# Graph layers and a top-k FFN on one core: selection by 16-bit halves, a quarter of the edge rows stored from another stage, statistics aggregated later

## What was changed

Four parts. (1) In the node stage the statistics of the gathered rows stay as they come from the statistics instruction and are turned into mean and variance once in 28 pairs, by five instructions. (2) In the third edge layer, every fourth tile is no longer stored to `edge_out`, but scattered to `out` by GpSimd from where it was computed; the selection stage scatters the other 147, through a ring of 7 in place of 14. (3) The weights are mapped to integers of the same order, cut in an upper and a lower half of 16 bits, and searched in 8 rounds each as floats; the search for the number has 8 rounds as before, by the same new loop. (4) The first 24 eights are taken in turn from the even and the odd columns, the 25th from all. Beside these, `ox` is cleared by GpSimd and not by VectorE, and the lower halves of the FFN weights are made at the start of the last stage.

```diff
 def statistics_dst(k):
+    if k.at(U) == 0:
+        alone(dve, xc_done, k.turn(U) * 3)
     dve.wait_ge(XD_LD[k.at(7)], 32 * (k.turn(7) + 1))
     for s in range(2):
-        last = v_.bn_stats(stats_dst[:, k.at(2), s, :], xd[:, k.at(7), s, :])
+        last = v_.bn_stats(raw_dst[:, k.at(U) * 2 + s, :], xd[:, k.at(7), s, :])
 def aggregate_dst(k):
-    alone(dve, xs_done, k.n + 1)
-    for s in range(2):
-        last = v_.bn_aggr(mv_turn[:, k.at(U), s, :], stats_dst[:, k.at(2), s, :])
+    if k.at(U) == U - 1 or isinstance(k.n, int) and k.n == PAIRS - 1:
+        ... five tensor operations on 2 * 28 raw groups at once ...
 def store_edge(v):
-    sp.wait_ge(fin3_done, v.n + 1)
-    sp.dma_start(edge_out3[v.n], x2[:, v.at(U), :]).then_inc(OUT_ST[v.at(RING)], 16)
+    if v.at(RING) != RING - 1:
+        sp.wait_ge(fin3_done, v.n + 1)
+        sp.dma_start(edge_out3[v.n], x2[:, v.at(U), :]).then_inc(OUT_ST[v.at(RING)], 16)
+def put(t):                                             # GpSimd, third edge layer
+    pool.wait_ge(fin3_done, t + 1)
+    g.indirect_dma_start(out=out, out_offset=bass.IndirectOffsetOnAxis(ap=emit_i[:, t:t + 1], axis=0),
+                         in_=x2[:, t % U, :], in_offset=None, bounds_check=N - 1,
+                         oob_is_err=False).then_inc(OUT_ST[t % RING], 16)
-for t in range(ET + 18):
+for t in range(ET + 24):
     if t < ET:
         fetch(2, t)
+    if t >= 24 and (t - 24) % RING == RING - 1:
+        put(t - 24)
     q = (t - 17) // 4
     if t >= 17 and t % 4 == 1 and q < ET // 4:
         ...
-XO = 14
-MIDDLE = 126
+XO = 7
+STORED = [t for t in range(ET) if t % RING != RING - 1]
+MIDDLE = 120
+g.memset(ox[:, :, :, :], 0.0)                           # GpSimd; on VectorE before
-    (16 rounds, each: cand, 3 for as_float, 3 comparisons with w_all, matmul, enough, 3 copy_predicated)
+def search(found, first, lowest, values, compare, advance, target, scratch, rounds):
+    ...
+    with dve.Fori(0, rounds) as b:
+        step = b * 3 + count[0]
+        for k in range(3):
+            last = v_.tensor_scalar(scratch[k], values, tried[:, k:k + 1], 0.0, compare, ALU.add,
+                                    accum_out=cnt[:, k:k + 1])
+        last.then_inc(c_cnt, 1)
+        v_.tensor_scalar(ahead[:, :], ..., found[:, 0:1], None, ALU.add).then_inc(c_step, 1)
+        alone(dve, c_step, step + 1)
+        alone(dve, c_tot, b + (first + 1))
+        v_.tensor_scalar(flags[:, :], bank[6][:, 0:3], target, 0.0, advance, ALU.add,
+                         accum_out=digit[:, 0:1]).then_inc(c_ready, 1)
+        alone(dve, c_ready, b + (first + 1))
+        v_.scalar_tensor_tensor(out=tried[:, :], ...).then_inc(c_step, 1)
+        v_.scalar_tensor_tensor(out=found[:, :], ...).then_inc(c_step, 1)
+        alone(dve, c_step, step + 3)
+search(found_u, 0, 0.0, upper[:, :], ALU.is_ge, ALU.is_ge, float(K_SEL), plenty, 8)
+...
+search(found_l, 8, 1.0, lower[:, :], ALU.is_ge, ALU.is_ge, float(K_SEL), plenty, 8)
+...
+search(upto, 17, 0.0, equal_no[:, :], ALU.is_le, ALU.is_lt, need[:, 0:1], ..., NUMBER_DIGITS)
-with dve.Fori(0, BASE) as t:
-    v_.max(top8[:, :], keys[:, :]).then_inc(c_take, 1)
-    alone(dve, c_take, t * 2 + 1)
-    v_.tensor_copy(lists[:, bass.ds(t * 8, 8)], top8[:, :])
-    v_.match_replace(keys[:, :], top8[:, :], keys[:, :], 0.0).then_inc(c_take, 1)
-    alone(dve, c_take, t * 2 + 2)
+halves = (slice(0, CAND, 2), slice(1, CAND, 2))
+for t in range(BASE // 2):
+    for h in range(2):
+        if t:
+            dve.wait_ge(c_take, t * 4 - 1 + h)
+        o = (t * 2 + h) * 8
+        v_.max(lists[:, o:o + 8], keys[:, halves[h]]).then_inc(c_take, 1)
+    for h in range(2):
+        dve.wait_ge(c_take, t * 4 + 1 + h)
+        o = (t * 2 + h) * 8
+        v_.match_replace(keys[:, halves[h]], lists[:, o:o + 8], keys[:, halves[h]], 0.0).then_inc(c_take, 1)
+... the 25th eight from keys[:, :] ...
-v_.memset(ox[:, :, :, :], 0.0)
-v_.tensor_tensor(f1_lo[:, :, :], f1_in[:, :, :], f1_hi[:, :, :].bitcast(F32), ALU.subtract)
-v_.tensor_tensor(f2_lo[:, :, :], f2_in[:, :, :], f2_hi[:, :, :].bitcast(F32), ALU.subtract)
 # start of the last stage, VectorE (and TensorE waits for f_low before the first turn)
+v_.tensor_tensor(f1_lo[:, :, :], f1_in[:, :, :], f1_hi[:, :, :].bitcast(F32), ALU.subtract).then_inc(f_low, 1)
+v_.tensor_tensor(f2_lo[:, :, :], f2_in[:, :, :], f2_hi[:, :, :].bitcast(F32), ALU.subtract).then_inc(f_low, 1)
```

More of the change, by code:

```diff
@@ L331, in gnn_ffn @@
         xd = ring("xd", [P, 7, 2, D])
-        stats_dst = ring("stats_dst", [P, 2, 2, 6])
-        mv_turn = ring("mv_turn", [P, U, 2, 2])
+        raw_dst = ring("raw_dst", [P, 2 * U, 6])
+        apart, square, spreads = (ring(k, [P, 2 * U]) for k in ("apart", "square", "spreads"))
         n_last = zeros
@@ L363, in gnn_ffn @@
             "n_ld", "n_step", "n_turned", "n_root", "n_ready", "n_st"))
-        n_line, xs_done, xm_done, xc_done = (sem(k) for k in ("n_line", "xs_done", "xm_done", "xc_done"))
+        n_line, xs_done, xc_done = (sem(k) for k in ("n_line", "xs_done", "xc_done"))
         rs_flat, shift_flat, dot_flat = (a[:, :, :].rearrange("p n k -> p (n k)") for a in (rs_all, shift_all, dot_all))
@@ L814, in aggregate_dst @@
-                    alone(dve, xs_done, k.n + 1)
-                    for s in range(2):
-                        last = v_.bn_aggr(mv_turn[:, k.at(U), s, :], stats_dst[:, k.at(2), s, :])
[L817 to L826, removed]
+                    if k.at(U) == U - 1 or isinstance(k.n, int) and k.n == PAIRS - 1:
+                        n = (k.at(U) + 1) * 2
+                        first, done = (k.n - k.at(U)) * 4, k.turn(U) * 3
+                        dve.wait_ge(xs_done, k.n + 1)
+                        v_.tensor_tensor(apart[:, 0:n], raw_dst[:, 0:n, 1], raw_dst[:, 0:n, 4], ALU.subtract)
+                        v_.tensor_tensor(spreads[:, 0:n], raw_dst[:, 0:n, 2], raw_dst[:, 0:n, 5], ALU.add).then_inc(xc_done, 1)
+                        alone(dve, xc_done, done + 1)
+                        v_.scalar_tensor_tensor(out=square[:, 0:n], in0=apart[:, 0:n], scalar=D / 4.0, in1=apart[:, 0:n],
+                                                op0=ALU.mult, op1=ALU.mult).then_inc(xc_done, 1)
+                        alone(dve, xc_done, done + 2)
+                        v_.tensor_tensor(mv_dst_flat[:, bass.ds(first, 2 * n)].rearrange("p (t c) -> p t c", c=2)[:, :, 0],
+                                         raw_dst[:, 0:n, 1], raw_dst[:, 0:n, 4], ALU.add)
+                        v_.tensor_tensor(mv_dst_flat[:, bass.ds(first, 2 * n)].rearrange("p (t c) -> p t c", c=2)[:, :, 1],
+                                         spreads[:, 0:n], square[:, 0:n], ALU.add).then_inc(xc_done, 1)
@@ L882, in _ @@
                 v_.tensor_tensor(n_tab[T, :, :, 0].bitcast(F32), n_inv[T, :, :], n_half[T, :, :], ALU.mult).then_inc(n_ready, 1)
-                more = [*stages, (statistics_dst, HOOK, PAIRS - NP), (aggregate_dst, HOOK + 1, PAIRS - NP),
-                        (keep_dst, HOOK + 1, PAIRS - NP)]
+                more = [*stages, (statistics_dst, HOOK, PAIRS - NP), (aggregate_dst, HOOK, PAIRS - NP)]
                 plain(HOOK, HOOK + U, NP, more, U)
@@ L1003, in _ @@
                 last_visit(sp, [(load_own(2), 0), (load_x, 3), (store_edge, 22)], 22)
-                for s in range(RING):
+                for s in range(RING - 1):
                     sp.wait_ge(OUT_ST[s], 16 * ROUNDS)
@@ L1052, in _ @@
                                         ALU.pow).then_inc(pow3_done, 1)
+                pool.wait_ge(OUT_ST[RING - 1], 16 * ROUNDS)
             @block.tensor
@@ L1152, in _ @@
                 inv_src, inv_dst = got_src[:, :, 0].bitcast(F32), got_dst[:, :, 0].bitcast(F32)
-                v_.tensor_scalar(veps_d[:, :], mv_dst[:, :, 1], EPS, None, ALU.add)
-                v_.tensor_scalar(minus_d[:, :], mv_dst[:, :, 0], -1.0, None, ALU.mult).then_inc(e_var, 1)
+                v_.tensor_scalar(veps_d[:, :], mv_dst[:, :, 1], 1.0 / D, EPS, ALU.mult, ALU.add)
+                v_.tensor_scalar(minus_d[:, :], mv_dst[:, :, 0], -0.5, None, ALU.mult).then_inc(e_var, 1)
                 link(v_.tensor_tensor(norm[:, :], inv_src, inv_dst, ALU.mult))
@@ L1273, in gnn_ffn @@
         shifts = sb("shifts", [P, 32], I32)
-        digits = sb("digits", [P, 16, 3], I32)
-        digits_f = sb("digits_f", [P, 16, 3])
+        digits = sb("digits", [P, 17, 3], I32)
+        digits_f = sb("digits_f", [P, 17, 3])
+        w_map = sb("w_map", [P, CAND], I32)
+        w_low = sb("w_low", [P, CAND], I32)
+        upper, lower = sb("upper", [P, CAND]), sb("lower", [P, CAND])
+        found_u, found_l = sb("found_u", [P, 1]), sb("found_l", [P, 1])
+        tried, ahead, flags = sb("tried", [P, 3]), sb("ahead", [P, 3]), sb("flags", [P, 3])
+        digit = sb("digit", [P, 1])
         heavier = sb("heavier", [P, CAND])
@@ L1278, in gnn_ffn @@
         equal_no = sb("equal_no", [P, CAND])
-        short = sb("short", [P, 3])
```

(133 more changed lines are left out.)

12 lines of the change are left out of this document (removed).

## The program it belongs to

```python
x = x + gnn(layernorm(x), edges)        # x: 50000 x 256, 25000 edges sorted by dst
# gnn: three layers  out[d] = sum over edges and the own row of (x @ W)[s] * norm + b,
#      gelu after the first two;  norm = deg^-1/2[s] * deg^-1/2[d]
x = x + ffn(layernorm(x))
# ffn: weights = n @ wr + br;  the 24999 rows of greatest weight (top_k, ties by index)
#      get  y = (gelu(n @ w1 + b1) @ w2 + b2) * weight;  the other rows get 0
# and the normalised rows n are added to all rows
```

## Baseline

| what | value |
| --- | --- |
| time before, median of 3 runs (lowest, highest) | 3970.86 us (3965.39, 3975.21) |
| the profiled execution's own time, and its span | 3972.23 us, 3970.4 us |
| busy PE, DVE, ACT, POOL over the span | 3468.2, 2850.4, 2252.2, 2570.4 us |
| node stage, 500 to 600 us: busy PE, DVE, POOL | 95.89, 91.68, 73.76 us of 100 |
| node stage, 600 to 700 us: busy PE, DVE, POOL | 99.59, 94.68, 76.11 us of 100 |
| third edge layer, 2260 to 2310 us: busy PE, DVE, POOL | 43.58, 46.60, 29.89 us of 50 |
| selection, 2500 to 2550 us: busy PE, DVE, POOL | 4.71, 31.69, 38.12 us of 50 |
| last stage, 2800 to 2850 us: busy PE, DVE, POOL | 50.00, 23.47, 27.12 us of 50 |
| matmuls of L1711, 64 to a turn | 1664, which is 26 turns |

### Profiler output for the unedited kernel

How to read it: one execution, slowest core, us unless ns; L and a number is a source line. 1 busy time by engine, 2 the same in 40 slices (tenths; PEclk the granted TensorE clock), 3 DMA queues, 4 the chain that set the end, 5 groups by cost and what they waited for, 6 DMA issues and landing times. The chain is left out here.

```text
span 3970.4 us, 90526 instructions
## 1 busy us (share of the span) xinstructions
PE 3468.2 (87%) x24452; PEld 3188.3 (80%) x24452; DVE 2850.4 (72%) x8852; ACT 2252.2 (57%) x4527; POOL 2570.4 (65%) x2712
## 2 busy tenths in 40 slices
PE   4999999999999699989989883004999999999998
PEld 3999999999999688889977773004999999999997
DVE  3888999999988688878879997672445444444454
ACT  2777677676777577755547664002555555555554
POOL 4886577777888787756656555775555555555555
PEclk7999999999999899999999997556999999999999
DMA  5998788888666499978879886552111111111110
GB/s 99 206 214 237 263 275 288 270 286 273 229 208 212 134 277 267 267 237 264 270 217 272 251 254 208 172 175 71 45 43 45 48 45 43 44 48 47 41 31 17
DMA packets 525275, 684.11 MB, mean 172 GB/s; under 512 B 100771, under 2 KB 355898, under 8 KB 524766
## 3 DMA queue, kind: packets, MB, share of 16 engines
q1 hardware_dynamic: 427058, 506.24, 41.3%
q0 software_dynamic: 93456, 173.60, 15.5%
q10 hardware_dynamic: 4400, 0.05, 0.1%
HBM read 328.59 MB, written 363.29 MB: 174 GB/s over the span
## 5 line engine op out<-in xcount | busy, mean ns | idle before, releaser
L1799 DVE TENSOR_TENSOR hid_lo<-hid,hid_hi 128x512 fp32r<-128x512 f32 x416 | 287.9, 692 | 585.3 <-ACT hid_hi L1760 585.3
L396 PE MATMUL bank<-w_hi,xt_lo 128*128 128x256 f32 x2352 | 663.8, 282 | 0.0
L395 PE MATMUL bank<-w_lo,xt_hi 128*128 128x256 f32 x2352 | 662.7, 282 | 0.0
L394 PE MATMUL bank<-w_hi,xt_hi 128*128 128x256 f32 x2352 | 662.4, 282 | 0.0
L1756 ACT ACTIVATE hid<-bank,fb_col 128x512 f32<-128x512 f32 x416 | 287.0, 690 | 552.8 <-PE bank L1697 552.8
L1015 POOL DMA_INDIRECT msg<-rows,got_src x392 | 376.0, 959 | 191.3 <-PE bank L1063 118.9
L637 ACT ACTIVATE xt_hi<-bank 128x512 fp32r<-128x512 f32 x588 | 310.6, 599 | 297.1 <-PE bank L589 295.7
L1711 PE MATMUL bank<-f_hi,hid_hi 128*128 128x256 f32 x1664 | 473.2, 284 | 0.0
L1714 PE MATMUL bank<-f_lo,hid_hi 128*128 128x256 f32 x1664 | 470.9, 283 | 0.0
L1713 PE MATMUL bank<-f_hi,hid_lo 128*128 128x256 f32 x1664 | 470.6, 283 | 0.0
L395 PEld LDWEIGHTS bank<-w_lo,xt_hi 128*128 128x128 f32 x2352 | 446.3, 190 | 26.5
(11 more groups left out here) (290 smaller groups left out, 10635.4 us busy)
## 6 DMA issues: line engine op xcount, KB each, us to landing
rows<-hid SPq DMA_DIRECT2D x392, 256.0 KB
rows<-n SPq DMA_DIRECT2D x196, 256.0 KB
rows<-eo SPq DMA_DIRECT2D x392, 128.0 KB
own<-rows SPq DMA_DIRECT2D x392, 128.0 KB
xin<-in_x_dram SPq DMA_DIRECT2D x195, 256.0 KB, 3.2
out_dram<-xin SPq DMA_DIRECT2D x195, 256.0 KB, 4.2
x_dst<-xd SPq DMA_DIRECT2D x98, 256.0 KB
own<-x_dst SPq DMA_DIRECT2D x196, 128.0 KB
```

The costliest lines, as they stand in the source:

```text
L394: nc.tensor.matmul(out_ps, hi(k), whi(k), start=False, stop=False, skip_group_check=True)
L395: nc.tensor.matmul(out_ps, hi(k), wlo(k), start=False, stop=False, skip_group_check=True)
L396: last = nc.tensor.matmul(out_ps, lo(k), whi(k), start=False, stop=(k == KC - 1), skip_group_check=True)
L1799: v_.tensor_tensor(hid_lo[:, f % 4, :], hid[:, f % 2, :], hid_hi[:, f % 4, :].bitcast(F32), ALU.subtract).then_inc(hl_done, 1)
```

## A guess before measuring

The prediction took GpSimd's scatters to end the selection stage, with VectorE to be moved out of the way as well. Its sum was 3971 - 63 + 2 + 2 + 4 - 5 = 3911 us, range 3896 to 3938 us.

## Measured

Faster: a run takes 1.2% less time than it did.

The changed kernel takes 3920.62 us (median of 4 runs, 3917.22 to 3923.05) against 3971.28 us before; the ratio is 0.9875, with a 95% interval of 0.9863 to 0.9887. The forecast was 3911 us with a range of 3896 to 3938. The profiled execution after has a span of 3921.2 us, 49.2 us less than before.

The account below looks back on a forecast made before the run.

Parts of the forecast that it names:

- 49 scatters at 1.28 us each, which is 63 us: Selection stage: moving 49 scatters into the third edge layer leaves 147 and takes 63 us off the path.
- VectorE brought out of the way: Selection stage: shorter search rounds and half-width eights bring VectorE to about 2620 us, ahead of scatters ending near 2645 us.
- The scatters end the selection, before and after, and a ring of 7 buffers feeds them in time: Selection stage: scatters at 1.28 us each end it; a ring turn of 9 us covers some 6 us of load and scatter.
- The selection gains 61 us: Selection stage: 63 us less from moved scatters, 2 us more for clearing `ox` on GpSimd; forecast difference -61 us.
- the 2 us for clearing `ox` on GpSimd: Selection stage: clearing `ox` on GpSimd was counted as a cost of 2 us.
- The lower halves of the weights hide behind the first lookups of the last stage: Start of the last stage: making the lower halves is hidden by the first lookups; forecast difference 0.
- The third edge layer costs 4 us for slack that the 49 scatters take from GpSimd there: Third edge layer: GpSimd waits about 2.1 us per four tiles, a put takes 1.3 of them; 4 us allowed.
- The node stage gives back 5 us at most: Node stage: VectorE loses 196 aggregations of 0.15 us, but TensorE is busy 96 to 100%; 5 us back at most.
- The end of the edge stage costs 2 us: End of the edge stage: the tail store was counted as a cost of 2 us.
- A 27th turn of the last stage, if the extraction by halves leaves more keys over: Last stage: over 8 spilled keys in a partition add 48 us; with an edge layer 20 us slower, about 3979 us; slower 0.04.

## Review

### Why the prediction was right, and which of its steps missed

The main cause of the gain: two queues ran side by side in the selection stage, and the change took work from both. Before, GpSimd's 196 scatters of computed rows to the output ended the stage at 278.7 us and VectorE's search and extraction were through at 248.4 us. With 49 scatters moved into the third edge layer and VectorE's program left alone, the stage fell to 246.9 us, where VectorE ends it. With VectorE's new program and all 196 scatters, it took 273.5 us and the kernel was no faster (ratio 1.0014). With both, it takes 207.0 us, 71.7 less. Alone the two are worth 31.8 and 5.2 us; the other 35 come only when both are there. That is how the forecast argued: 49 scatters at 1.28 us each, which is 63 us, and VectorE brought out of the way.

- *The scatters end the selection, before and after, and a ring of 7 buffers feeds them in time.* Right. 147 scatters run from 2466.3 to 2656.5 us, 1.30 us each with all disturbances; VectorE has 31 us to spare. The forecast put a search round at 4.6 us (measured 4.4 to 4.6) and two eights of the extraction, one from each half of the columns, at 2 us (measured 1.6). By its estimates VectorE would be through 184 us after the stage begins; it was at 176 us.
- *The selection gains 61 us.* It gained 71.7. Two terms were left out and one was too high. VectorE used to clear `ox` and make the lower halves of the FFN weights in this stage, while GpSimd scattered: one scatter took 4.99 us in place of 0.98 and a next 1.90, which is 4.9 us, and the run of scatters is shorter by it (67.3 us less, where 49 of them make 62.7). The time from the last scatter's start to the last stage fell from 10.8 to 6.3 us; with the rest of the change but all 196 scatters it was 10.2 us, so it came with the smaller number of scatters, but why is not known. And the 2 us for clearing `ox` on GpSimd cost 0.2: the clearing takes 1.94 us, but before, GpSimd had waited 2.17 us for the first load in that place.
- *The lower halves of the weights hide behind the first lookups of the last stage.* They don't quite. They are done at 2667.3 us, before the first rows land at 2679.5, but the first two lookups of GpSimd took 2.50 and 1.85 us beside them and not 1.0; the last stage is 2.6 us longer. With only the scatters moved, and so the lower halves left in the selection, it kept its 1256 us.
- *The third edge layer costs 4 us for slack that the 49 scatters take from GpSimd there.* This step failed most. The layer grew by 14.8 us, and the moved scatters have little to do with it: alone they add 1.3 us. The cost that the sum put at nothing is that of VectorE's loop over 28 tiles, which stalls each time it begins again, 2.5 to 3.3 us before and 4.9 to 6.3 after; with no scatter moved it stalls as long as after (layer 403.1 us), with the old statistics of the node stage as short as before (388.0 us), and with 24 empty instructions ahead of the loop nearly so (390.0 us, stalls of 3.1 to 3.8 us). The new statistics' code, two stages ahead, moved the loop to a worse place: there a second pause of 2.6 to 4.2 us follows the one at the branch, and the empty instructions remove it.
- *The node stage gives back 5 us at most.* 9.4 us between the two traces. In five traces with the new statistics that stage ends at 1361.3 to 1368.9 us, in three with the old at 1370.7 to 1376.3: the means differ by 8.9 us. But with the old statistics put back into the changed kernel it took 3920.62 us in its runs, ratio 0.9856 (0.9839 to 0.9872), no slower than the changed kernel with 0.9875 (0.9863 to 0.9887). As the kernel stands, this part of the change is worth nothing.
- *The end of the edge stage costs 2 us.* It costs 9.8: 13.5 us in place of 3.7 from the last finished tile on. The last of the moved scatters starts at 2443.6 us, the DMA engines are idle from 2446 us, and the selection starts at 2455.7. With the last five of them stored as before it is 5.2 us, so the wait is for the late scatters. What fills the time after the engines fall idle isn't in the trace and stays open.
- *A 27th turn of the last stage, if the extraction by halves leaves more keys over.* It did not come: 1664 matmuls are 26 turns.

So the time of 3911 us was 10 us too low, and that it came so near is in part luck, for larger errors of both signs cancel: 11 us too little gain in the selection and 4 in the node stage, against 11 us too little loss in the third layer, 8 at its end, 3 in the last stage, and 5 us in the first two edge layers. Those 5 belong to no part of the change as far as the runs show: over all eight traces these layers take 662 to 669 us, with no order in which parts were there.

The Trainium skill (Runtime: NRT & Kernel Launch, section Instruction fetch mechanics) says that a taken branch whose target lies outside the small window of pages held for the engine forces a fetch before execution goes on, and that instructions are streamed in pages of 256. The traces agree with the first as far as they go: a pause stands at each of the loop's four returns to its start, VectorE waits for nothing else that the profile shows, and packets of the instruction queue pass in it. That the pause is the fetch is argued and not shown, and the second pause stands three register instructions behind the branch. The size of the page no run here settles.

### What to carry to other kernels

Where two queues of nearly the same length run side by side, price each with the other's end as a floor: a cut of either alone showed 32 and 5 us here, the two together 72. After any change to a looped program, compare the waits that name nothing at each loop's start, in all stages; a stage whose source is untouched can pay for code removed ahead of it, and a few empty instructions ahead of the loop tell (24 gave 11.6 us of the layer back; the whole kernel has the ratio 0.9848 with them and 0.9875 without, and the intervals just meet). And when work moves into another stage, price that stage's end too: the last indirect DMA held it for 10 us.

### What the hardware showed that was not expected

- A loop of VectorE, 506 trace records long, stalled at each start of its body by an amount that goes with its place in the program: 2.4 to 3.3 us with the old code ahead of it, 4.9 to 7.4 us with the new, 3.1 to 4.5 us with the new and 24 or 152 empty instructions. The long stalls have a second pause just inside the body. The loops of the first two edge layers show no such stall, none above 1.2 us.
- An indirect DMA issued by GpSimd while VectorE subtracts one 128x2048 operand of SBUF from another takes 1.85 to 2.50 us in place of 1.0. The timeline of the kernel after:

```profile
2662.74 2.32 DVE L1817 TENSOR_TENSOR f_lo<-f_in,f_hi 128x2048 fp32r<-128x2048 f32 x1 [31.01 <-PEq L1352]
2663.45 2.50 POOL L1637 DMA_INDIRECT about<-meta_dram,ask_i  x1 [0.53 <-POOL ask_i L1631]
2664.98 2.28 DVE L1818 TENSOR_TENSOR f_lo<-f_in,f_hi 128x2048 fp32r<-128x2048 f32 x1
2666.25 1.85 POOL L1637 DMA_INDIRECT about<-meta_dram,ask_i  x1 [0.30 <-issue]
2668.40 0.95 POOL L1637 DMA_INDIRECT about<-meta_dram,ask_i  x1 [0.30 <-issue]
```

  The Trainium skill (SBUF — State Buffer, section Who interferes with whom) says that VectorE and GpSimd share a pair of SBUF ports, and infers that such a subtraction leaves the making of descriptors alone. Here the two lookups beside it took 1.5 and 0.9 us longer, also in the kernel with all scatters left in the selection (2.50 and 1.84 us), and the measurement decides.
- With an indirect store as the last of a stage the next began 13.5 us after the last finished tile, some 12 us from the store's start (2443.6 to 2455.7 us); with plain stores alone it began 3.7 us after the last tile.
